# Three of ten groups scaled by VectorE, and 28 leaves in place of 32, in a DLRM interaction kernel

**Trace summary.** One profiled execution on the slowest core, in us unless ns is written; L12 is line 12 of the kernel. 1 busy time (PEld: TensorE's weight loads), 2 busy tenths in 40 slices (PEclk: granted clock), 3 DMA queues, 4 the chain that ended last, 5 costly groups with the idle time before them and its releaser, 6 DMA issues.

```text
span 1325.6 us, 23656 instructions
## 1 busy us (share of the span) xinstructions
PE 1279.3 (97%) x5072; PEld 935.2 (71%) x5072; DVE 908.4 (69%) x1957; ACT 1146.4 (86%) x4186; POOL 658.8 (50%) x642
## 2 busy tenths in 40 slices
PE   0899999999999999999999999999999999999998
PEld 0577777777777777777787777777777777777553
DVE  2388777777657777877846787777746787787600
ACT  1599999999869999999959999999968999999712
POOL 7756555556535556555534655555634555322100
PEclk9999999999999999999999999999999999999889
DMA  6786777677637767667646766767745776765400
GB/s 177 187 188 142 147 151 160 146 152 151 137 76 156 158 144 155 144 148 157 146 88 134 153 146 151 154 140 155 150 97 123 159 147 147 155 124 121 82 0 0
DMA packets 97083, 180.56 MB, mean 136 GB/s; under 512 B 16955, under 2 KB 30032, under 8 KB 97020
## 3 DMA queue, kind: packets, MB, share of 16 engines
q0 software_dynamic: 48128, 103.38, 45.3%
q1 hardware_dynamic: 46504, 72.91, 17.3%
q10 hardware_dynamic: 2388, 3.60, 1.0%
HBM read 74.00 MB, written 5.12 MB: 60 GB/s over the span
## 4 chain that ended last, share of the span: by engine, by line
PE 91%; ACT 3%; DVE 2%; DMA 1%; POOL 1%; issue 1%; SPq 0%; DVEq 0%; ACTq 0%
PE pt L358 21%; PE pt L360 21%; PE pt L359 21%; PE pv L342 14%; PE px L379 5%; PE pg L368 5%; ACT m L504 2%; DVE m L636 1%; PE px L334 1%; PE pt L455 1%; PE pt L391 1%; PE pt L393 1%; POOL looked L272 1%; DMA m<-m 1%; PE pt L392 1%
## 5 line engine op out<-in xcount | busy, mean ns | idle before, releaser
L504 ACT ACTIVATE m<-pt,x 128x128 f32<-128x128 f32 x3968 | 1080.3, 430 | 80.2 <-PE pt L360 56.3
L358 PE MATMUL pt<-w1h,vh 128*128 128x512 f32 (+1 forms) x1280 | 630.0, 492 | 3.0 <-DVE vl L603 1.8
L360 PE MATMUL pt<-w1h,vl 128*128 128x512 f32 (+1 forms) x1280 | 499.6, 390 | 0.0
L359 PE MATMUL pt<-w1l,vh 128*128 128x512 f32 (+1 forms) x1280 | 499.1, 390 | 0.0
L614 DVE SCALAR_TENSOR_TENSOR m<-pt,x,m 128x128 f32<-128x128 f32 x1024 | 288.1, 344 | 286.4 <-PE pt L360 260.8
L272 POOL DMA_INDIRECT looked<-tables_dram,idx_now x330 | 381.7, 1157 | 124.8 <-issue 108.4
L636 DVE TENSOR_TENSOR m<-m 128x512 f32<-128x512 f32 (+2 forms) x512 | 389.8, 761 | 16.3 <-DMA m<-m 3.2
L291 POOL DMA_DIRECT2D m<-m x128 | 124.2, 970 | 408.0 <-DVE m L614 311.2
L358 PEld LDWEIGHTS pt<-w1h,vh 128*128 128x128 f32 x1280 | 241.2, 188 | 109.7 <-issue 52.5
L359 PEld LDWEIGHTS pt<-w1l,vh 128*128 128x128 f32 x1280 | 242.3, 189 | 97.1 <-issue 50.3
L360 PEld LDWEIGHTS pt<-w1h,vl 128*128 128x128 f32 x1280 | 240.9, 188 | 51.6
(11 more groups left out here) (40 smaller groups left out, 218.1 us busy)
## 6 DMA issues: line engine op xcount, KB each, us to landing
m<-m POOLq DMA_DIRECT2D x128, 512.0 KB, 5.2
pairs<-xt_dram SPq DMA_DIRECT2D x224, 234.0 KB
m<-m POOLq DMA_DIRECT2D x128, 256.0 KB, 4.9
fields<-xt_dram SPq DMA_DIRECT2D x32, 234.0 KB
looked<-tables_dram,idx_now POOLq DMA_INDIRECT x330, 4.1
xt_dram<-looked SPq DMA_DIRECT2D x64, 53.6 KB
xrow<-xt_dram SPq DMA_DIRECT2D x32, 78.0 KB
xt_dram<-looked SPq DMA_DIRECT2D x32, 48.8 KB
```

Source lines behind the costliest of these rows:

```text
L358: pe.matmul(out, vh[:, par, pts], w1h[:, cols], start=True, stop=False)
L359: pe.matmul(out, vh[:, par, pts], w1l[:, cols], start=False, stop=False)
L360: pe.matmul(out, vl[:, par, pts], w1h[:, cols], start=False, stop=True).then_inc(t_ready, 1)
L504: ins = nc.scalar.activation(m[:, c % 2, leaf(i), :], pt[:, n % BANKS, k * S:(k + 1) * S], ACT.Copy, scale=x[:, par, c, i:i + 1])
```

**Old kernel.**

| what | before |
| --- | --- |
| time, median of 3 runs (lowest, highest) | 1324.05 us (1323.3, 1329.49) |
| profiled execution: its time, its span | 1327.41 us, 1325.6 us |
| TensorE (PE) busy | 1279.3 us, 97% |
| ScalarE (ACT) busy | 1146.4 us, 86% |
| VectorE (DVE) busy | 908.4 us, 69% |
| GpSimd (POOL) busy | 658.8 us, 50% |
| granted TensorE clock, mean | 0.994 |
| chain of waits by engine | PE 91%, ACT 3%, DVE 2%, DMA 1%, POOL 1%, issue 1% |
| ScalarE's scaling (line 504) | 3,968 instructions, 1080.3 us |
| VectorE's scaling (line 614) | 1,024 instructions, 288.1 us |
| lower addition (line 291), issue to landing | 128 transfers of 512 KB, median 5.2 us |

**Computes.**

```python
x0 = xk = e                                   # (1024, 39, 16), rows of 39 tables
for idx, s in enumerate([128, 128, 128]):
    w = weights[idx].reshape(39, fk, s)
    xk = jnp.einsum('bid,bjd,ijs->bsd', x0, xk, w) + biases[idx][None, :, None]
    ...
z = jnp.sum(jnp.concatenate(outs[1:], axis=1), axis=-1)
h = relu(concat([z, dense_ctx]) @ W_top1 + b_top1)
h = relu(h @ W_top2 + b_top2)
y = h @ W_top3
```

**Modification.** VectorE scales groups 3, 6 and 9, onto the leaves of groups 0, 5 and 8; ScalarE scales the other seven, into 28 leaves less one. b1 lies in a tile of its own and is an operand of VectorE's scaling where group 8 has no fourth field. The tree has four instructions and waits for both transfers at its first; the middle transfer now waits for VectorE's group 6 as well as for ScalarE's group 7. VectorE's order within a block is its group 3, the tree of the block before, group 6, group 9, with the products for layer 0 and the diagonal spread between. The waits for a free bank name the group that held it.

```diff
-DVE_GROUPS = (4, 9)
-ACT_GROUPS = (0, 1, 2, 3, 5, 6, 7, 8)
+DVE_GROUPS = (3, 6, 9)
+ACT_GROUPS = (0, 1, 2, 4, 5, 7, 8)
-LEAVES = 32
-STEPS = 5
-ONTO = {4: 2, 9: 7}
+LEAVES = 28
+STEPS = 4
+ONTO = {3: 0, 6: 5, 9: 8}
-def leaf(i):
-    return i if i < 16 else i - 4
+def leaf(n, k):
+    return 4 * ACT_GROUPS.index(n) + k
...
 def add_low(q, c):
-                pool.wait_ge(act_scaled, b * NA + ACT_GROUPS.index(3) + 1 + RING)
-                pool.wait_ge(dve_scaled, b * ND + 1 + 1)
+                pool.wait_ge(act_scaled, (b + 1) * NA + ACT_GROUPS.index(4) + 1)
+                pool.wait_ge(dve_scaled, (b + 1) * ND + DVE_GROUPS.index(3) + 1)
 def add_mid(q, c):
-                pool.wait_ge(act_scaled, b * NA + ACT_GROUPS.index(6) + 1 + RING)
+                pool.wait_ge(act_scaled, (b + 1) * NA + ACT_GROUPS.index(7) + 1)
+                pool.wait_ge(dve_scaled, (b + 1) * ND + DVE_GROUPS.index(6) + 1)
-                pool.dma_start(m[:, c % 2, 16:20, :], m[:, c % 2, 20:24, :], accum_op=ALU.add)...
+                pool.dma_start(m[:, c % 2, 20:24, :], m[:, c % 2, 16:20, :], accum_op=ALU.add)...
 def post(q, par, c, n):
-                if n in DVE_GROUPS:
-                    pe.wait_ge(dve_scaled, b * ND + DVE_GROUPS.index(n) + 1)
+                occupant, since = (n - BANKS, b + 1) if n >= BANKS else (n + GROUPS - BANKS, b)
+                if occupant in DVE_GROUPS:
+                    pe.wait_ge(dve_scaled, since * ND + DVE_GROUPS.index(occupant) + 1)
                 else:
-                    pe.wait_ge(act_scaled, b * NA + ACT_GROUPS.index(n) + 1)
+                    pe.wait_ge(act_scaled, since * NA + ACT_GROUPS.index(occupant) + 1)
 def scale(q, par, c, n):    # VectorE
-                for k, (i, onto) in enumerate(zip(FIELDS[n], FIELDS[ONTO[n]])):
-                    mm = m[:, c % 2, leaf(onto), :]
-                    ins = nc.vector.scalar_tensor_tensor(mm, pt[...], x[:, par, c, i:i + 1], mm, ALU.mult, ALU.add)
+                for k, i in enumerate(FIELDS[n]):
+                    mm = m[:, c % 2, leaf(ONTO[n], k), :]
+                    onto = mm if k < len(FIELDS[ONTO[n]]) else b1[:]
+                    ins = nc.vector.scalar_tensor_tensor(mm, pt[...], x[:, par, c, i:i + 1], onto, ALU.mult, ALU.add)
 def add(q, c, step, first=False):
                 if step == 0:
                     dve.wait_ge(low_added[c], (q + 1) * 16)
-                    dve.wait_ge(act_scaled, (b + 1) * NA + RING)
-                    dve.wait_ge(dve_scaled, (b + 1) * ND + 1)
+                    dve.wait_ge(mid_added[c], (q + 1) * 16)
+                    dve.wait_ge(act_scaled, (b + 2) * NA)
+                    dve.wait_ge(dve_scaled, (b + 2) * ND)
-                n, other = ((8, 24), (4, 4), (4, 16), (2, 2), (1, 1))[step]
-                if step == 2:
-                    dve.wait_ge(mid_added[c], (q + 1) * 16)
+                n, other = ((8, 20), (4, 4), (2, 2), (1, 1))[step]
 def quad(q, par, n=2, ahead=2):    # VectorE
                 for c in range(QBLOCKS):
-                    if c < 2 and ahead > 0:
-                        product(q + 1, 1 - par, 2 * c + 2)
-                        product(q + 1, 1 - par, 2 * c + 3)
-                    if c == 1 and ahead > 0:
-                        product(q + 1, 1 - par, 6)
-                    if c == 2:
-                        diagonal(q, par, n == 0)
-                    if c == 3 and ahead > 1:
-                        product(q + 2, par, 0)
-                    scale(q, par, c, 4)
+                    if c == 0 and ahead > 0:
+                        product(q + 1, 1 - par, 2)
+                    scale(q, par, c, 3)
                     if c == 3 and ahead > 0:
                         split_v(q + 1, 1 - par)
                     if c > 0 or n > 0:
                         for step in range(STEPS):
                             add(*before, step, n == 0 or (n == 1 and c == 0))
+                    scale(q, par, c, 6)
+                    if c < 2 and ahead > 0:
+                        product(q + 1, 1 - par, 2 * c + 3)
+                    if c == 2:
+                        diagonal(q, par, n == 0)
+                    if c == 3 and ahead > 1:
+                        product(q + 2, par, 0)
+                    scale(q, par, c, 9)
+                    if c < 2 and ahead > 0:
+                        product(q + 1, 1 - par, 2 * c + 4)
                     if c == 3 and ahead > 1:
                         product(q + 2, par, 1)
-                    scale(q, par, c, 9)
```

More of the change, by code:

```diff
@@ L40 @@
 FIELDS = [range(4 * n, 4 * n + 4) for n in range(8)] + [range(32, 35), range(35, 39)]
-DVE_GROUPS = (4, 9)
-ACT_GROUPS = (0, 1, 2, 3, 5, 6, 7, 8)
+DVE_GROUPS = (3, 6, 9)
+ACT_GROUPS = (0, 1, 2, 4, 5, 7, 8)
 BANKS = 5
-RING = BANKS - 1
 NA, ND = len(ACT_GROUPS), len(DVE_GROUPS)
 SLOTS = QBLOCKS * GROUPS
-LEAVES = 32
-STEPS = 5
-ONTO = {4: 2, 9: 7}
+LEAVES = 28
+STEPS = 4
+ONTO = {3: 0, 6: 5, 9: 8}
 STORED = 16 * PARTS
@@ L101, in bass_dlrm_cin_tower @@
         m = sb("m", [P, 2, LEAVES, S])
+        b1 = sb("b1", [P, S])
         y = sb("y", [P, QBLOCKS, S])
@@ L295, in add_mid @@
                 b = q * QBLOCKS + c
-                pool.wait_ge(act_scaled, b * NA + ACT_GROUPS.index(6) + 1 + RING)
+                pool.wait_ge(act_scaled, (b + 1) * NA + ACT_GROUPS.index(7) + 1)
+                pool.wait_ge(dve_scaled, (b + 1) * ND + DVE_GROUPS.index(6) + 1)
                 pool.sem_inc(additions_begun, 1)
-                pool.dma_start(m[:, c % 2, 16:20, :], m[:, c % 2, 20:24, :], accum_op=ALU.add).then_inc(mid_added[c], 16)
+                pool.dma_start(m[:, c % 2, 20:24, :], m[:, c % 2, 16:20, :], accum_op=ALU.add).then_inc(mid_added[c], 16)
             def quad(q, par, before, looks=True):
@@ L411, in quad @@
                         layer2(q, LAYER2_AT[at], q + 2)
-            pe.sem_inc(act_scaled, RING)
-            pe.sem_inc(dve_scaled, 1)
-            pe.wait_ge(consts_in, 16 * 6)
+            pe.sem_inc(act_scaled, NA)
+            pe.sem_inc(dve_scaled, ND)
+            pe.wait_ge(consts_in, 16 * 5)
             pe.wait_ge(w0_ready, 1)
@@ L436, in _ @@
             pe.wait_ge(mlp_in, 7 * 16)
-            pe.wait_ge(act_scaled, QUADS * QBLOCKS * NA + RING)
+            pe.wait_ge(act_scaled, (QUADS * QBLOCKS + 1) * NA)
+            pe.wait_ge(dve_scaled, (QUADS * QBLOCKS + 1) * ND)
             pe.wait_ge(z_kept, SEGMENTS - 1)
@@ L473, in _ @@
             act.dma_start(b2[:], t["b2"]).then_inc(consts_in, 16)
-            for half in range(2):
-                act.dma_start(m[:, half, LEAVES - 1, :], t["b1"].partition_broadcast(P)).then_inc(consts_in, 16)
+            act.dma_start(b1[:], t["b1"].partition_broadcast(P)).then_inc(consts_in, 16)
             act.dma_start(w1raw.rearrange("p (i s) -> p i s", s=S),
                           t["w1"].rearrange("(i j) s -> j i s", j=S)).then_inc(w1_in, 16)
-            act.wait_ge(consts_in, 16 * 6)
+            act.wait_ge(consts_in, 16 * 5)
             nc.scalar.activation(b2x[:], b2[:], ACT.Copy, scale=float(D)).then_inc(b2_ready, 1)
@@ L503, in scale @@
                 for k, i in enumerate(FIELDS[n]):
-                    ins = nc.scalar.activation(m[:, c % 2, leaf(i), :], pt[:, n % BANKS, k * S:(k + 1) * S], ACT.Copy,
+                    ins = nc.scalar.activation(m[:, c % 2, leaf(n, k), :], pt[:, n % BANKS, k * S:(k + 1) * S], ACT.Copy,
                                                scale=x[:, par, c, i:i + 1])
@@ L609, in scale @@
                 dve.wait_ge(x_ready, q + 1)
-                dve.wait_ge(act_scaled, b * NA + ACT_GROUPS.index(ONTO[n]) + 1 + RING)
+                dve.wait_ge(act_scaled, (b + 1) * NA + ACT_GROUPS.index(ONTO[n]) + 1)
                 dve.wait_ge(t_ready, b * GROUPS + n + 1)
-                for k, (i, onto) in enumerate(zip(FIELDS[n], FIELDS[ONTO[n]])):
-                    mm = m[:, c % 2, leaf(onto), :]
-                    ins = nc.vector.scalar_tensor_tensor(mm, pt[:, n % BANKS, k * S:(k + 1) * S], x[:, par, c, i:i + 1], mm,
-                                                         ALU.mult, ALU.add)
+                for k, i in enumerate(FIELDS[n]):
+                    mm = m[:, c % 2, leaf(ONTO[n], k), :]
+                    onto = mm if k < len(FIELDS[ONTO[n]]) else b1[:]
+                    ins = nc.vector.scalar_tensor_tensor(mm, pt[:, n % BANKS, k * S:(k + 1) * S], x[:, par, c, i:i + 1],
+                                                         onto, ALU.mult, ALU.add)
                 ins.then_inc(dve_scaled, 1)
@@ L667, in quad @@
                             add(*before, step, n == 0 or (n == 1 and c == 0))
+                    scale(q, par, c, 6)
[8 more added lines that the diff above has]
+                        product(q + 1, 1 - par, 2 * c + 4)
                     if c == 3 and ahead > 1:
                         product(q + 2, par, 1)
-                    scale(q, par, c, 9)
-            dve.wait_ge(consts_in, 16 * 6)
+            dve.wait_ge(consts_in, 16 * 5)
```

**Predicted.** The prediction took TensorE to bound the steady quads, ScalarE only the first and last; 4 us won at the end and 1 us at the start gave 1324 - 5 = 1319 us, 8 times in 10 between 1307 and 1338 us.

**Effect.** The edit cost 3.7% of the run time.

| what | after |
| --- | --- |
| time, median of 4 runs (lowest, highest) | 1373.53 us (1371.81, 1381.44) |
| kernel before, beside it, median of 4 runs | 1325.31 us |
| ratio, with its 95% interval | 1.0372 (1.0343 to 1.0400): slower |
| profiled execution: its time, its span | 1374.4 us, 1372.6 us |
| chain of waits by engine | PE 63%, DVE 8%, ACT 7%, issue 5%, DMA 3% |

ScalarE and VectorE did what the diff says: ScalarE's scaling fell by 512 instructions, from 3,968 to 3,456, and VectorE's grew by 512, from 1,024 to 1,408 that add onto a leaf and 128 that add b1. First the page of the kernel after: an engine's busy time and share, then ScalarE's scaling and the larger group of VectorE's, with their count, busy time, mean in ns, and the idle time of the engine ahead of them with what ended it. The last row is VectorE's other group, from the line view.

A forecast was written before the change was run, and what follows sets the result against it.

The forecast's parts named there:

- TensorE sets the pace and its work is untouched: Steady quads: TensorE is busy all 260 us from 380 to 640 us, so ScalarE's lost leaves shorten no quad.
- 5 us won where ScalarE is the limit: Last and first quads: ScalarE's dropped activations save 4 us at the end and 1 us in the first segment.
- The loop: Tree, VectorE's group 6, middle transfer's issue, landing of about 4 us, next tree: 8.4 us, under TensorE's 9.0 us a block.
- The way to the other side: Landing 4.9 us or above, loop 9.3 us, TensorE waits 0.3 us in about 110 blocks: about 1345 us; slower, 0.25.

**Why the prediction was wrong.**

**Main cause.** The change made the kernel 48 us slower because TensorE waits for VectorE to give back the PSUM bank of group 6. VectorE works in order, and there the tree of the block before, VectorE's four additions, stands ahead of group 6. Of the 47 us between the two traces, 43 lie in the 25 quads without layer 2 from the fourth load of x rows on, at 1.72 us each: 1.21 us in a quad's last block and 0.51 us in its second. With the middle transfer sent elsewhere and not waited for, the kernel took 1356.9 us and a quad 37.26 us; with the last block's tree cut to one instruction as well, it took 1327.2 us, against 1326.2 us for the kernel before in the same session, and a quad 36.05 us as before the change (all but the last two of the 25 in its trace).

**TensorE sets the pace and its work is untouched: right.** The prediction said that a quad that TensorE fills gets no shorter. TensorE was busy for all of the stretch from 380 to 640 us before, and for 252.91 us of it after. Nothing that ScalarE lost shortened a quad; ScalarE's waiting for TensorE ahead of its scaling rose from 56.3 to 231.3 us.

**5 us won where ScalarE is the limit: mis-sized at the end, wrong at the start.** The prediction had 4 us won at the end and 1 us at the start. From the last load of x rows to the end the change won 1.8 us in the traces, and up to the fourth load it lost 5.9 us. In the first quad the tree waited 4.69 us, until 66.68 us, and TensorE 4.19 us behind it for group 6; from 71.5 to 74.5 us, behind that gap, TensorE was granted 0.50 of its clock. With the middle transfer not waited for, 2.9 of the 5.9 us came back.

**The loop, 8.4 us against 9.0 us a block: the step that failed.** The prediction added up a loop of tree, group 6, issue of the middle transfer, its landing and the next tree, found 8.4 us, less than TensorE's mean block of 9.0 us, and so put TensorE's waiting for VectorE's banks at nothing.

First, the mean block was the wrong measure. From group 8 to group 8, TensorE's blocks of one quad before the change took 9.65, 9.62, 9.10 and 7.69 us, since the last one has one layer-0 slot and no Gram product. What a bank allows is also not a block but the groups until its next use. In the last block VectorE needs, from the end of group 3's product, 1.1 us for group 3, 0.75 for the split of the layer-0 result, 2.7 for the tree and 1.1 for group 6, about 5.7 us. Until it wants group 6's bank, TensorE needs six groups of 0.70 us and one of three fields, 0.53 us, so 4.7 us. That is an estimate of 1.0 us too long, where 1.21 us were lost. It could be made from the trace of the kernel before, which has the same times for split and groups. Where the block is longer on TensorE, in the three quads with layer 2, the wait was absent and the quads kept their 53.0 us.

Second, two terms of the loop were too small where it did cost time. The median landing, 4.2 us, is near the 4 us put down, and with it the loop stays under 9.0 us. But for the middle transfer of a first block, at 848 us in the kernel after, the issue came 1.6 us after group 6 in place of 0.56, as it also waits for ScalarE's group 7, and the landing took 6.0 us: 11.7 us from tree to tree.

The Trainium skill, PSUM — Partial Sum Buffer, section "Engine vs sequencer instructions", says that VectorE's queue is strictly first in, first out. The trace agrees: group 6's last matmul began at 834.74 us and its scaling only at 837.44 us, with split and tree ahead of it.

**The way to the other side, 1345 us by late landings: half right.** The prediction named a bank that VectorE returns late, but put the cause on the landing and the price at 0.3 us in each of 110 blocks, 33 us. The landing cost 0.51 us a quad, 25 x 0.51 = 12.8 us, where the tree that runs in the second block waited for a transfer that took about 6 us. The dearer part, 25 x 1.21 = 30.3 us, needs no transfer at all.

**The orders tried mend it only in part.** With group 6 before the tree in the last block only, the kernel took 1443.4 us: the product of the first layer-0 tile, behind the tree as well, then kept TensorE waiting for 2.24 us. With that product first as well it took 1354.5 us, with group 9 now 0.39 us late: 0.97 of the 1.72 us a quad came back with all the work done. So by the mean of the quads most of the last block's 1.21 us is a matter of order, yet in that short block the tree's 2.7 us delay something that TensorE wants in each order tried. Whether another order clears it, or whether VectorE has too much to do in that block, is not shown.

**What to carry to other kernels.**

When a job moves to an engine that works in order, set up its queue against the slots of the engine that waits, block by block: sum what stands ahead of the job, and compare it with the time until its buffer is wanted in the shortest block, not with the mean. An engine at 70% can stop one at 97%. And a reordering that cures one wait may only show the next thing in the queue: list all that stands behind the moved job, and when each is wanted.

**What the runs showed of the hardware.**

- With group 6 before the tree in the last block only, a gap of 2.24 us on TensorE was followed by about 3 us at 0.51 of the clock, matmuls 0.43 us apart where 0.23 is usual; of the 23 like gaps in that trace, 19 had a lowered clock behind them and four did not. In the change itself the gap of 4.19 us in the first quad was followed by 3 us at 0.50, while behind a gap of 0.85 us in a later quad the granted clock was 1.00. The Trainium skill, TensorE: Matmul & The Clock Gate, section "What's actually happening", says that the clock has these two levels and that how busy TensorE has been decides between them. The trace agrees on the levels, with 1.00 ahead of the gap and 0.51 behind it.
- In the kernel after, the 256 KB accumulating transfer took 3.1 to 7.6 us to land, and 6.0 us in the second block's case, where the loads of the layer-0 tiles were being issued beside it. That they are the cause was not tested.
